# Writing out the expert loop and interleaving the next tile's 64-row products with the second layer

**Profiler page.** The page is one execution under the profiler, slowest core; times in us unless marked ns, Lnnn a source line. Parts: engine busy times, 40 slices in busy tenths (PEclk is TensorE's granted clock), DMA queues, the critical chain, the costliest instruction groups (busy, mean ns, idle before and its releaser), DMA issues.

```text
span 429.7 us, 7868 instructions
## 1 busy us (share of the span) xinstructions
PE 369.0 (86%) x2752; PEld 260.1 (61%) x2753; DVE 273.9 (64%) x858; ACT 149.9 (35%) x299; POOL 108.1 (25%) x141
## 2 busy tenths in 40 slices
PE   8995799888998798988988987889799999998273
PEld 5482277346483363833774536678699889887251
DVE  6699996941389982895042395757346655565783
ACT  1010032863118731178323560364243443342000
POOL 1089000530004500044001240401433443340100
PEclk9998799999899998999995896999899999999555
DMA  8676303000000000193002001120231121113504
GB/s 273 197 235 233 99 0 99 0 4 2 0 2 0 2 2 0 29 408 103 2 1 88 0 2 69 54 63 9 71 142 44 44 52 50 49 46 60 165 3 146
DMA packets 21571, 30.58 MB, mean 71 GB/s; under 512 B 9876, under 2 KB 18132, under 8 KB 21028
## 3 DMA queue, kind: packets, MB, share of 16 engines
q1 hardware_dynamic: 17812, 24.02, 17.2%
q0 software_dynamic: 2208, 5.29, 4.4%
q10 hardware_dynamic: 1520, 0.86, 0.7%
HBM read 24.20 MB, written 5.96 MB: 70 GB/s over the span
## 4 chain that ended last, share of the span: by engine, by line
PE 61%; DVE 19%; ACT 7%; issue 5%; DMA 3%; POOL 3%; another core or an unknown queue 1%; ACTq 0%; DVEq 0%; POOLq 0%
PE upper L1658 9%; PE ring L1644 6%; PE upper L1508 5%; PE ring L1492 4%; PE ring L1648 4%; ACT probs L661 4%; PE ring L1401 4%; POOL probs L591 2%; PE ring L1407 2%; PE upper L1564 2%; PE upper L1425 2%; PE upper L1443 2%; PE ring L1345 2%; ACT probs L743 2%; PE upper L1571 2%
## 5 line engine op out<-in xcount | busy, mean ns | idle before, releaser
L591 POOL TENSOR_SCALAR_AFFINE_SELECT probs<-probs 128x256 f32<-128x256 f32 (+1 forms) x72 | 40.7, 565 | 173.7 <-ACT probs L661 172.8
L661 ACT ACTIVATE probs<-ring,ones 128x768 f32<-128x768 f32 (+1 forms) x54 | 52.0, 994 | 22.6 <-PE ring L1492 16.1
L743 ACT ACTIVATE probs<-ring,qk 128x128 f32<-128x128 f32 x138 | 38.2, 378 | 57.9 <-PE ring L1648 38.5
L1658 PE MATMUL upper<-w,probs 128*128 x276 | 49.7, 330 | 3.3 <-ACT probs L743 1.4
L1658 PEld LDWEIGHTS upper<-w,probs 128*128 128x128 f32 x276 | 44.3, 190 | 5.3 <-issue 5.0
L1492 PE MATMUL ring<-qk 32*128 32x512 f32 (+3 forms) x276 | 43.4, 527 | 3.1 <-ACT probs L661 3.1
L1508 PE MATMUL upper<-probs,va 128*32 128x512 f32 (+3 forms) x384 | 34.2, 451 | 12.3 <-POOL probs L591 12.3
L607 POOL DMA_INDIRECT ffn_by_token<-probs,target x23 | 22.8, 991 | 71.9 <-DVE probs L1136 71.0
L1644 PE MATMUL ring<-xsT,qk 128*128 128x128 f32 x276 | 36.4, 283 | 2.1 <-ACT xsT L735 2.1
L792 DVE SCALAR_TENSOR_TENSOR wide<-w,wdw,wide 128x1024 f32<-128x1024 f32 (+1 forms) x36 | 36.5, 1063 | 0.4
L1644 PEld LDWEIGHTS ring<-xsT,qk 128*128 128x128 f32 x276 | 33.6, 195 | 3.6 <-issue 2.4
(11 more groups left out here) (337 smaller groups left out, 645.7 us busy)
## 6 DMA issues: line engine op xcount, KB each, us to landing
w<-in_w SPq DMA_DIRECT2D x1, 4608.0 KB, 14.5
w1a<-in_w1a SPq DMA_DIRECT2D x1, 3072.0 KB, 10.1
w<-in_x SPq DMA_DIRECT2D x4, 512.0 KB, 3.7
w<-in_x SPq DMA_DIRECT2D x8, 256.0 KB, 4.9
w1b<-in_w1b SPq DMA_DIRECT2D x1, 1536.0 KB, 14.5
tokens<-x_all SPq DMA_DIRECT2D x4, 384.0 KB, 14.7
x_all<-ffn_by_token SPq DMA_DIRECT2D x4, 384.0 KB, 4.8
wide<-scores_linear SPq DMA_DIRECT2D x1, 1024.0 KB
```

The costliest lines, as they stand in the source:

```text
L591: nc.gpsimd.affine_select(diag, diag, heads + [[1, P]], ALU.is_ge, minus_one, base=0, channel_multiplier=-1).then_inc(p_ready, 1)
L661: nc.scalar.activation(squares(n), score_bank(b, n)[:, :, 0:unit_width(n)], ACT.Square, bias=ones[:, 0:1], scale=0.25).then_inc(sq_done, 1)
L743: nc.scalar.activation(hT[slot][:, c, :], ring[slot][:, c % 2, P * (c // 2):P * (c // 2) + P], ACT.Gelu_apprx_tanh, bias=b1_col[slot][:, c ...
L1658: last = nc.tensor.matmul(att[2][:, 0:D], hT[slot][:, c, :], w2[:, bass.ds((e * HC + c) * D, D)], start=(c == 0), stop=(c == HC - 1))
```

**Timings so far.**

- time, median of 3 runs: 428.35 us (428.01 to 432.27)
- span of the profiled execution: 429.7 us
- TensorE matmul busy, whole span: 369.0 us (86%)
- TensorE matmul busy, 317 to 390 us: 71.48 of 73.00 us, granted clock 1.00
- VectorE, ScalarE, GpSimd busy, whole span: 273.9, 149.9, 108.1 us
- chain that ended last: PE 61%, DVE 19%, ACT 7%, issue 5%

**Computes.**

```
probs = softmax(x @ Wg + bg);  comb = one_hot(argmax(probs), E) * max(probs)
h = gelu(einsum('bnd,edh->ebnh', x, W1) + b1)      # first layer, 192 -> 768
y = einsum('ebnh,ehd->ebnd', h, W2) + b2           # second layer, 768 -> 192
ffn_out = einsum('ebnd,bne->bnd', y, comb)
v = clip(ffn_out @ Wv + bv, -3, 3)                 # one number per token
# v runs through a continued fraction over the tokens of a batch; its features
# (masked by the tokens' scores) are added to ffn_out
```

**Modification.** TensorE's and ScalarE's loops over pairs of tiles are unrolled. On TensorE `up` is split into `up_wide` (128-row products) and `up_narrow` (a 64-row product). From tile 5 on the order is: `up_wide` of tile i+1, transposes of tile i+2, then the second layer of tile i, where each of its first three chunks is followed by two 64-row products of tile i+1. On ScalarE the copy of tile i+1's transposed tokens stands ahead of the GELU of tile i throughout. The last tile's second layer goes to the bank `misc` and no longer waits until the previous output is taken; the mask's transpose moves to a bank of `ring[1]`.

```diff
+        def down_out(i):
+            return (misc if i == SLOT_TILES - 1 else att[2])[:, 0:D]
+        mask_bank = ring[1][0:TT, 0, 0:P]
...
-            def pair(i, last=False):
-                gelu(2 * i + 1, 1)
-                copy_slots(2 * i + 2, 0)
-                gelu(2 * i + 2, 0)
-                if not last:
-                    copy_slots(2 * i + 3, 1)
...
-            with act.Fori(1, TILE_PAIRS - 1) as i:
-                pair(i)
-            pair(LAST_PAIR, last=True)
+            gelu(3, 1)
+            copy_slots(4, 0)
+            gelu(4, 0)
+            copy_slots(5, 1)
+            for i in range(5, SLOT_TILES):
+                if i + 1 < SLOT_TILES:
+                    copy_slots(i + 1, (i + 1) % 2)
+                gelu(i, i % 2)
...
+            def up_wide(i, slot):
+                pe.wait_ge(w1_fetched, 3 * i + 1)
+                pe.wait_ge(xst_copied, i + 1)
+                ahead(pe, gelu_done, HC * (i - 1))
+                for c in range(HC):
+                    nc.tensor.matmul(up_out(slot, c), w1_wide[slot][:, P * c:P * c + P], xsT[slot][:, 0, :],
+                                     start=(c < 2), stop=False)
+
+            def up_narrow(slot, c):
+                rows = slice((D - P) * (c % 2), (D - P) * (c % 2 + 1))
+                return nc.tensor.matmul(up_out(slot, c), w1_pair[slot][rows, P * (c // 2):P * (c // 2) + P],
+                                        xsT[slot][rows, 1, :], start=False, stop=(c >= HC - 2))
...
+            def down_and_narrow(i, slot):
+                e = pe.value_load(te_i[0:1, bass.ds(i, 1)], min_val=0, max_val=E - 1)
+                pe.wait_ge(ys_copied, i)
+                pe.wait_ge(w1_fetched, 3 * (i + 1) + 2)
+                for c in range(HC):
+                    last = down_chunk(i, slot, e, c)
+                    if c < UPS:
+                        up_narrow(1 - slot, 2 * c)
+                        narrow = up_narrow(1 - slot, 2 * c + 1)
+                        if c == UPS - 1:
+                            narrow.then_inc(up_done, 1)
+                last.then_inc(dn_done, 1)
...
-            with pe.Fori(2, TILE_PAIRS - 1) as i:
-                expert_pair(i)
-            expert_pair(LAST_PAIR, last=True)
-            down(SLOT_TILES - 1, 0)
+            for i in range(SURE - 1, SLOT_TILES - 1):
+                up_wide(i + 1, (i + 1) % 2)
+                if i + 2 < SLOT_TILES:
+                    turn_slots(i + 2, i % 2, i // 2 + 2)
+                down_and_narrow(i, i % 2)
+            down(SLOT_TILES - 1, (SLOT_TILES - 1) % 2)
```

More of the change, by code:

```diff
@@ L407, in build @@
                (b1t, "b1t"), (slot_ids, "slot_ids"), (empty_id, "empty_id")]
-        TILE_PAIRS = (SLOT_TILES - 1) // 2
-        LAST_PAIR = TILE_PAIRS - 1
-        assert SLOT_TILES % 2 == 1
         IN_DRAM = SLOT_TILES - 2
@@ L1127, in take_out @@
                 dve.wait_ge(dn_done, i + 1)
-                V.tensor_tensor(ys[i % 4][:, 0:D], att[2][:, 0:D], b2[:, bass.ds(e * D, D)], ALU.add
+                V.tensor_tensor(ys[i % 4][:, 0:D], down_out(i), b2[:, bass.ds(e * D, D)], ALU.add
                                 ).then_inc(ys_copied, 1)
@@ L1202, in _ @@
             dve.wait_ge(mt_done, 1)
-            V.tensor_copy(mask_t[:], misc[0:TT, 384:384 + P]).then_inc(mt_copied, 1)
+            V.tensor_copy(mask_t[:], mask_bank).then_inc(mt_copied, 1)
             dve.wait_ge(lanes_turned, 1)
@@ L1635, in turn_slots, with up_out @@
                 nc.tensor.transpose(bank[:, P:2 * P], xs[slot][:, P:2 * P], ident[:]).then_inc(xst_done, 1)
-            def up(i, slot):
-                pe.wait_ge(w1_fetched, 3 * i + 2)
+            def up_out(slot, c):
+                return ring[slot][:, c % 2, P * (c // 2):P * (c // 2) + P]
+            def up_wide(i, slot):
+                pe.wait_ge(w1_fetched, 3 * i + 1)
                 pe.wait_ge(xst_copied, i + 1)
                 ahead(pe, gelu_done, HC * (i - 1))
-                out = [ring[slot][:, c % 2, P * (c // 2):P * (c // 2) + P] for c in range(HC)]
@@ L1643, in up @@
                 for c in range(HC):
-                    nc.tensor.matmul(out[c], w1_wide[slot][:, P * c:P * c + P], xsT[slot][:, 0, :],
+                    nc.tensor.matmul(up_out(slot, c), w1_wide[slot][:, P * c:P * c + P], xsT[slot][:, 0, :],
                                      start=(c < 2), stop=False)
+            def up_narrow(slot, c):
+                rows = slice((D - P) * (c % 2), (D - P) * (c % 2 + 1))
+                return nc.tensor.matmul(up_out(slot, c), w1_pair[slot][rows, P * (c // 2):P * (c // 2) + P],
+                                        xsT[slot][rows, 1, :], start=False, stop=(c >= HC - 2))
@@ L1646, in up, with down_chunk @@
+            def up(i, slot):
+                up_wide(i, slot)
+                pe.wait_ge(w1_fetched, 3 * i + 2)
                 for c in range(HC):
-                    rows = slice((D - P) * (c % 2), (D - P) * (c % 2 + 1))
-                    last = nc.tensor.matmul(out[c], w1_pair[slot][rows, P * (c // 2):P * (c // 2) + P],
-                                            xsT[slot][rows, 1, :], start=False, stop=(c >= HC - 2))
+                    last = up_narrow(slot, c)
                 last.then_inc(up_done, 1)
+            def down_chunk(i, slot, e, c):
+                if c % 2 == 0:
+                    pe.wait_ge(gelu_done, HC * i + c + 2)
+                return nc.tensor.matmul(down_out(i), hT[slot][:, c, :], w2[:, bass.ds((e * HC + c) * D, D)],
+                                        start=(c == 0), stop=(c == HC - 1))
@@ L1652, in down @@
             def down(i, slot):
                 e = pe.value_load(te_i[0:1, bass.ds(i, 1)], min_val=0, max_val=E - 1)
-                ahead(pe, ys_copied, i)
+                if i < SLOT_TILES - 1:
+                    ahead(pe, ys_copied, i)
                 for c in range(HC):
[L1656 to L1660, removed]
+                    last = down_chunk(i, slot, e, c)
@@ L1664, in _ @@
             pe.wait_ge(s_w2, 32)
[L1666 to L1673, removed]
             turn_slots(0, 0, 1, att[2])
@@ L1699, in _ @@
             turn_slots(5, 1, 3)
-            with pe.Fori(2, TILE_PAIRS - 1) as i:
-                expert_pair(i)
-            expert_pair(LAST_PAIR, last=True)
-            down(SLOT_TILES - 1, 0)
+            for i in range(SURE - 1, SLOT_TILES - 1):
[4 more added lines that the diff above has]
+            down(SLOT_TILES - 1, (SLOT_TILES - 1) % 2)
             pe.wait_ge(mask_ready, 1)
-            nc.tensor.transpose(misc[0:TT, 384:384 + P], mask[:], ident[:]).then_inc(mt_done, 1)
+            nc.tensor.transpose(mask_bank, mask[:], ident[:]).then_inc(mt_done, 1)
             pe.wait_ge(s_scan, 16)
```

**Forecast.** The prediction took TensorE to bound the expert loop from tile 5, up to tile 20's second layer. Its terms, -2.9 + 6.1 + 3.9 = +7.1 us, gave 435.4 us, range 426.5 to 439.5.

**Effect.** Run time went up by 4.8%.

The changed kernel takes 449.64 us (median of 4; 446.86 to 451.44) against 428.18 us on the same chip: ratio 1.0483, 95% interval 1.0426 to 1.0541. It is 21.5 us slower; 435.4 us was predicted, with a range up to 439.5. Ratios and intervals compare the fast executions of each kernel alone. Beside the later kernels the one before took 430.3 and 430.9 us, so some 2 us of the 21.5 may be spread between series.

What follows compares the result with a forecast made beforehand.

Steps and rivals of the forecast that it cites:

- 0.09 us a switch: Expert loop: each change between 128 and 64 rows loses 0.09 us; four more a tile, 6.1 us over 17 tiles.
- Lost overlap, 3.9 us: Expert loop: three separate pairs of 64-row products overlap less than six in a run, 0.23 us a tile, 3.9 us.
- At most 2.9 us to be gained from waits: Second-layer steps up to tile 20: unrolling and ScalarE finishing well ahead can take away at most 2.9 us.
- TensorE bounds the stretch: From tile 5 TensorE's matmuls run almost without a gap at the full clock; ScalarE and VectorE have time left.
- The last tile's own bank: Behind tile 20's second layer, stores and loads take longer than TensorE's remaining work, so this bank gives almost nothing.
- The feared opposite: Rival, expert loop: gaps not paid per change, long chunks hide short weight loads and make up lost overlap; about 425.5 us.

**Why the prediction was wrong in size.**

The direction was right, the size was not: 7.1 us of loss were forecast, 21.5 measured, outside the range. The forecast added up three terms: 2.9 us gained from waits, 6.1 us lost at switches between 128-row and 64-row products, 3.9 us lost because 64-row products overlap less.

**Main cause.** The change raises the number of switches between 128-row and 64-row products from two to six a tile, and each switch costs TensorE about 0.2 us: 4 x 0.2 x 17 tiles = 13.6 us. A tile without waits grew from 4.60 to 5.36 us. Breaking up the first layer of the kernel before into three such pieces, with its second layer and its loops untouched, cost 16.6 us (447.5 against 430.9), in 22 tiles instead of 17. Putting the six 64-row products of a tile among the second layer's chunks in one, two or three groups, so with two, four or six switches, gave tiles of 4.57, 4.97 and 5.37 us. Letting the products of the three groups run over all 128 rows, which is more work in the same places (and other sums), took 440.9 us instead of 449.6, and a tile of 4.85. At a switch the weight load begins together with its matmul (352.07 and 352.08 us); where the row count stays it begins 0.16 us ahead (355.31 and 355.47). The Trainium skill, "TensorEngine Tiling (Array Packing)", Key Properties, states that changing the tiling mode drains TensorE while changing only the tile does not. The trace fits that, with about 0.1 us lost before the first instruction of the new kind and 0.1 us behind it, and none between 64-row products on opposite halves; that a drain is what takes the time, no run shows by itself.

**The step that failed: 0.09 us a switch.** The prediction priced a switch at 0.09 us, four more a tile, from the gap ahead of the first 64-row product and the one ahead of the transpose (0.21 and 0.22 us instead of 0.116). It didn't look at the gap behind: the first 64-row instruction is followed after 0.213 us instead of 0.111, and a 128-row one that comes first is also held longer. This was to be seen in the profile before: the first instructions of a group of 64-row products are 373 ns long, the others 272. Both sides together are 0.20 us a switch. The term was forecast as 6.1 us and is 13.6.

**Lost overlap, 3.9 us.** Also wrong, it is zero. The prediction read from the trace that a 64-row product on alternating halves starts every 0.118 us, evenly, though its two instructions need about 0.23, and concluded that three separate pairs would overlap less than six in a run. The single starts show another pattern: the two products of a pair start within 0.007 us of each other and run side by side, so three separate pairs hold the whole gain. This error hid part of the one above: together the two terms were 10.0 us where 13.6 were due. Without the lost overlap the sum would have been +3.2 us, within 1% of the time before, so the clear call for slower rested in part on a loss that isn't there: that much of the right direction is luck.

**At most 2.9 us to be gained from waits.** Nothing was gained in time. Written out but not interleaved, the kernel took 432.0 against 430.3 us, ratio 1.0029 (0.9983 to 1.0076). The prediction compared all steps with the first, 4.56 us; the next three, also without a wait, took 4.63, 4.58 and 4.63, so only 2.2 of the 2.9 us were waits. The written-out tile does take less, 4.53 us, but late reads and late gathers took that back. The idle time ahead of the second layer was not the loop's overhead: TensorE's sequencer waits for the gathered rows of a later tile and only then reads the number of this tile's expert, and the second layer started no sooner than 0.86 us behind that read. In the changed kernel waits make up 5.4 us of sixteen steps, 3.1 us more than before, since the 64-row products no longer stand ahead of the transposes and less queued work covers the read. That the read causes such idle time was shown on a kernel with all six 64-row products in one group among the second layer's chunks: 437.3 us with the read behind the wait, 431.3 with it ahead. On the changed kernel itself no run shows it.

**What held.** TensorE bounds the stretch, and the granted clock isn't part of it (0.98 in both loops). The last tile's own bank is worth nothing measurable: from the end of tile 20's second layer to the end it is 41.0 us before and also in the kernel that has that bank but no interleaving. The feared opposite, that the second layer's chunks hide the short weight loads of the 64-row products, did not come about. Even with the six products in one group, so two switches a tile, and the early read, the interleaving only equals the kernel before (ratio 0.9994, 0.9957 to 1.0032).

The sum for the loop: 16 steps x 0.76 = 12.2 us and 3.1 us more waits make the 15.3 us between the two chains of waits. The 0.76 us a step are, by the starts of single instructions, four switches more (0.79) and a change back to 128 rows that costs 0.05 us more ahead of a second-layer chunk than ahead of a transpose, less 0.07 that writing out the loop saves. The rest of the 21.5 us lies outside the loop or between executions: in the two profiled ones the loop began 1.9 us later, in code ahead of it, where five kernels with the same code began up to 4.9 us earlier; and the profiled execution before was itself some 3 us longer than the median (an estimate: spans are 1.8 us shorter than times in most runs here, so its 429.7 us stand for about 431.5). No run isolates that part.

**What to carry to other kernels.**

Keep TensorE products with the same number of rows together, and count the switches when you reorder: in fp32 at the granted clock of 1.00 one cost as much as nearly two 128-row instructions with 128 columns. When a price is read from a trace, look at the intervals on both sides of the boundary, instruction by instruction. A register that a later product needs is read ahead of waits for DMAs, not behind them, or a late DMA can cost the read's time as well.

**What the runs showed of the hardware.**

- A switch between 128 and 64 rows costs about 0.2 us at the granted clock of 1.00, half ahead of the first instruction of the new kind and half between its first and second. The weight load isn't ahead of its matmul there (352.07 and 352.08 us, elsewhere 0.16 us ahead). Kernels that differ only by two switches a tile have tiles of 4.57, 4.97 and 5.37 us. The change from 64-row products to a transpose costs less, about 0.15 us (0.203 and 0.166 us where 0.11 and 0.11 are undisturbed).
- Two 64-row fp32 products on opposite halves start 0.007 us apart and together take 0.22 us, as one 128-row product of the same columns does. The Trainium skill, "TensorE: Matmul & The Clock Gate", Measured speedup vs the span model, counts about 4 ns more for each further product packed on other rows. The trace agrees in kind, with 7 ns.
- Reading an address register on TensorE took at least 0.86 us from the read to the first product that uses it, of which the load itself is 0.30 us. In these loops it was hidden only where enough work was queued ahead.
- The releaser that the profile named for one such idle time was a copy on VectorE; reading the number earlier removed the idle time, with that copy unchanged.
